# Graph attention on one core: attention three steps behind the scores, Y's first bank one step later, scores first in the last group

## The edit

The attention of a step follows three steps behind its scores instead of two (`LAG`), and everything behind it moves with it: the normalization by head, the split of the attention's result, its transposing, the store. Y's first bank moves from step 4 to step 5, and V's first bank from 5 to 4. Both banks of Y then use the same PSUM bank, so that Y's second bank waits until VectorE has summed the first (`y_summed`), except for the last group's, which use one each. In the last group TensorE makes the scores of the next step ahead of the attention.

```diff
-    TASKS = ((Q, 0), (Q, 1), (K, 0), (K, 1), (Y, 0), (V, 0), (V, 1), (Y, 1))
+    TASKS = ((Q, 0), (Q, 1), (K, 0), (K, 1), (V, 0), (Y, 0), (V, 1), (Y, 1))
+    LAG = 3
...
+    def y_bank_of(g, b):
+        return b if isinstance(g, int) and g == LAST else bank_of(Y, b)
...                                                              # SP, group
-                    if s == 2 and at_least(g, 1):
-                        turn_attn(g - 1, 0)
-                    if s == 2 and at_least(g, 2):
-                        store(g - 2, 1)
-                    if s == 5 and at_least(g, 1):
-                        turn_attn(g - 1, 1)
-                    if s == 7 and at_least(g, 1):
-                        store(g - 1, 0)
+                    if s in (1, 4) and at_least(g, 1):
+                        turn_attn(g - 1, s // 4)
+                    if s in (0, 2) and at_least(g, 2):
+                        store(g - 2, s // 2)
...                                                              # ScalarE, group
+                    if s in (0, 4) and at_least(g, 1):
+                        high_part_attn(g - 1, s // 4)
...
-                    if s == 3 and at_least(g, 1):
-                        high_part_attn(g - 1, 1)
...
-                    if s == 7:
-                        high_part_attn(g, 0)
...                                                              # VectorE, group
+                    if s in (1, 4) and at_least(g, 1):
+                        low_part_attn(g - 1, s // 4)
...
-                    before, slot = back(g, s, 3)
+                    before, slot = back(g, s, LAG + 1)
...
-                    if s == 1 and at_least(g, 1):
-                        low_part_attn(g - 1, 0)
-                    if s == 4 and at_least(g, 1):
-                        low_part_attn(g - 1, 1)
-                    if s == 5 and at_least(g, 1):
+                    if s == 6 and at_least(g, 1):
                         y_and_moments(g - 1, 0, nxt)
...                                                              # VectorE, behind the groups
             low_part_probs(LAST, SLOTS - 1)
+            head_norm(LAST, SLOTS - 4)
+            low_part_attn(LAST, 0)
+            y_and_moments(LAST - 1, 1, 1 - LAST % 2)
             head_norm(LAST, SLOTS - 3)
-            y_and_moments(LAST - 1, 1, 1 - LAST % 2)
-            low_part_attn(LAST, 0)
...                                                              # TensorE, step_bank, Y
-                    if has_next(g):
-                        pe.wait_ge(split_out, split_no(g + 1, *TASKS[s - 2]) + 1)
-                    elif i == 0:
-                        pe.wait_ge(split_out, split_no(g, V, 1) + 1)
+                    if i == 1:
+                        pe.wait_ge(y_summed, batch(g - 1, 0) + 1)
+                    elif has_next(g):
+                        pe.wait_ge(split_out, split_no(g + 1, K, 1) + 1)
...                                                              # TensorE, group
-                    before, slot = back(g, s, 2)
+                    before, slot = back(g, s, LAG)
+                    if not has_next(g) and s < SLOTS - 1:
+                        scores(g, s + 1, par)
                     if exists(before):
-                        attend(before, slot, par if s >= 2 else nxt)
-                    if s < SLOTS - 1:
-                        scores(g, s + 1, par)
-                    elif has_next(g):
-                        scores(g + 1, 0, nxt)
+                        attend(before, slot, par if s >= LAG else nxt)
+                    if has_next(g):
+                        if s < SLOTS - 1:
+                            scores(g, s + 1, par)
+                        else:
+                            scores(g + 1, 0, nxt)
...                                                              # TensorE, behind the groups
+            attend(LAST, SLOTS - 3, LAST % 2)
             attend(LAST, SLOTS - 2, LAST % 2)
-            pe.wait_ge(y_summed, batch(LAST - 1, 0) + 1)
+
             y_bank(LAST, 0)
```

More of the change, by code:

```diff
@@ L309, in _ @@
             turn_probs(LAST, SLOTS - 1)
+            store(LAST - 1, 0)
             turn_attn(LAST, 0)
@@ L351, in group @@
                         residual(g, 1, par, k)
-                    if s in (3, 5) and has_x_next2(g):
-                        low_part_x(pool, g + 2, (s - 3) // 2, par)
-                    if s == 6 and at_least(g, 1):
+                    if s in (3, 6) and has_x_next2(g):
+                        low_part_x(pool, g + 2, (s - 3) // 3, par)
+                    if s == 7 and at_least(g, 1):
                         normalize(g - 1, 0)
@@ L428, in group @@
                     high_part_probs(g, s)
-                    if s == 3 and at_least(g, 1):
-                        high_part_attn(g - 1, 1)
-                    if s in (2, 4) and has_x_next2(g):
-                        high_part_x(g + 2, (s - 2) // 2, par)
-                    if s == 7:
-                        high_part_attn(g, 0)
+                    if s in (2, 5) and has_x_next2(g):
+                        high_part_x(g + 2, (s - 2) // 3, par)
             for h in range(2):
@@ L455, in _ @@
             all_groups(act, group)
+            high_part_attn(LAST, 0)
             high_part_attn(LAST, 1)
@@ L521, in y_and_moments @@
                     dve.wait_ge(stored[b], 16 * g)
-                dve.scalar_tensor_tensor(out=y[b][:], in0=proj_ps[bank_of(Y, b)][:], scalar=1.0 / (UP * UP),
+                dve.scalar_tensor_tensor(out=y[b][:], in0=proj_ps[y_bank_of(g, b)][:], scalar=1.0 / (UP * UP),
                                          in1=x_res[:, par, b], op0=ALU.mult, op1=ALU.add).then_inc(y_summed, 1)
@@ L648, in y_bank @@
                 pe.wait_ge(a_turned[b], 16 * (g + 1))
-                dst = proj_ps[bank_of(Y, b)]
+                dst = proj_ps[y_bank_of(g, b)]
                 for ki in range(KC):
@@ L676, in step_bank @@
                     pe.wait_ge(x_lo_done, x_half_no(g + 2, 0))
-                if s == 0 or s == 1 and not at_least(g, 2):
-                    pe.wait_ge(split_out, split_no(g, V, s if not at_least(g, 1) else 1 - s) + 1)
-                elif s == 1:
+                if s >= 2:
+                    pe.wait_ge(split_out, split_no(g + 1, *TASKS[s - 2]) + 1)
+                elif not at_least(g, 1):
+                    pe.wait_ge(split_out, split_no(g, V, s) + 1)
+                elif s == 0:
+                    pe.wait_ge(split_out, split_no(g, V, 1) + 1)
+                elif at_least(g, 2):
                     pe.wait_ge(y_summed, batch(g - 2, 1) + 1)
-                elif s == 6 and at_least(g, 1):
-                    pe.wait_ge(y_summed, batch(g - 1, 0) + 1)
                 else:
-                    pe.wait_ge(split_out, split_no(g + 1, *TASKS[s - 2 if s < 6 else 2]) + 1)
+                    pe.wait_ge(split_out, split_no(g, K, 1) + 1)
                 split_bank(g + 1, kind, i, nxt)
```

## What the kernel has to compute

```python
# x (64, 128, 512) f32, adj (64, 128, 128) int32; 16 heads of 32
q, k, v = heads(x @ Wq + bq), heads(x @ Wk + bk), heads(x @ Wv + bv)
scores = einsum('bhqd,bhkd->bhqk', q, k) * (1 / sqrt(32))
scores = where(adj[:, None] == 0, -inf, scores)
attn = softmax(scores, axis=-1)
out = einsum('bhqk,bhkd->bhqd', attn, v)          # heads joined to (b, s, 512)
h = x + (out @ Wo + bo)
return (h - mean(h)) / sqrt(var(h) + 1e-5)
```

## The kernel as it stood

| what | value |
|---|---|
| median of 3 runs | 970.38 us |
| lowest, highest | 966.47, 970.94 us |
| the profiled execution | 969.65 us |
| its span in the profile | 967.9 us |
| TensorE (PE) busy | 884.4 us, 91% of the span |
| VectorE (DVE) busy | 824.4 us, 85% |
| ScalarE (ACT) busy | 686.0 us, 71% |
| GpSimd (POOL) busy | 274.1 us, 28% |
| mean granted TensorE clock | 0.975 |

### Profiler output for the unedited kernel

One profiled execution on the slowest core, in us unless ns is written; L12 is line 12 of the kernel. 1 busy time (PEld: TensorE's weight loads), 2 busy tenths in 40 slices (PEclk: granted clock), 3 DMA queues, 4 the chain that ended last, 5 costly groups with the idle time before them and its releaser, 6 DMA issues.

```text
span 967.9 us, 34884 instructions
## 1 busy us (share of the span) xinstructions
PE 884.4 (91%) x11784; PEld 606.3 (63%) x11784; DVE 824.4 (85%) x3449; ACT 686.0 (71%) x1745; POOL 274.1 (28%) x386
## 2 busy tenths in 40 slices
PE   6899989999999999999999999999999999999654
PEld 4666556666666666666666666666666666666321
DVE  5778888998999898889998889989999989998851
ACT  5766777777777777777777777777777777777640
POOL 0212233332323333232333323233232323322211
PEclk9999999999999999999999999999999999999876
DMA  7376777776667777666676766677676667667551
GB/s 283 62 135 127 138 151 160 166 159 146 145 141 157 161 164 160 147 145 141 155 166 158 167 146 141 144 156 162 157 168 147 147 140 157 157 157 148 94 119 50
DMA packets 362287, 143.33 MB, mean 148 GB/s; under 512 B 340752, under 2 KB 344848, under 8 KB 361872
## 3 DMA queue, kind: packets, MB, share of 16 engines
q1 hardware_dynamic: 362256, 142.93, 66.6%
HBM read 42.21 MB, written 16.78 MB: 61 GB/s over the span
## 4 chain that ended last, share of the span: by engine, by line
PE 36%; DVE 28%; DMA 19%; issue 10%; SPq 5%; DVEq 1%; ACT 0%; POOL 0%; POOLq 0%
PE proj_ps L610 29%; DMA aT<-a_pair 13%; DVE masked L496 9%; DVE p_pair L483 8%; DMA pT<-p_pair 6%; SPq L253 5%; PE score_ps L610 4%; PE av_ps L610 4%; DVE stats L525 2%; DVE y L522 2%; DVE qT_lo L476 2%; DVE a_pair L462 1%; DVE kT_lo L476 1%; DVE minus_max L496 1%; DVE inv_sum L505 1%
## 5 line engine op out<-in xcount | busy, mean ns | idle before, releaser
L410 ACT ACTIVATE probs<-masked,minus_max 128x128 f32<-128x128 f32 x1024 | 326.8, 390 | 215.1 <-DVE minus_max L496 212.6
L496 DVE CUSTOM_DVE_ANT_0 masked<-score_ps,mask 128x128 f32<-128x128 f32 x1024 | 236.2, 286 | 83.5 <-PE score_ps L610 75.2
L610 PE MATMUL proj_ps<-wo_hi,aT 128*128 128x512 f16 x512 | 169.1, 392 | 30.3 <-DMA aT<-a_pair 27.3
L483 DVE SCALAR_TENSOR_TENSOR p_pair<-probs,p_pair 128x512 f16<-128x512 f32 x256 | 195.0, 762 | 1.1 <-ACT p_pair L420 1.0
L420 ACT ACTIVATE p_pair<-probs 128x512 f16<-128x512 f32 x256 | 161.3, 630 | 24.9 <-DMA pT<-p_pair 10.5
L610 PEld LDWEIGHTS av_ps<-v_parts,pT 128*128 128x128 f16 x3072 | 111.2, 96 | 76.3 <-DMA pT<-p_pair 25.4
L610 PE MATMUL proj_ps<-xT_hi,wq_hi 128*128 128x256 f16 x512 | 141.6, 276 | 10.9 <-DVE wq_lo L579 8.3
L610 PE MATMUL av_ps<-v_parts,pT 128*128 128x33 f16 (+1 forms) x3072 | 117.1, 177 | 33.6 <-DMA pT<-p_pair 31.2
L225 POOL TENSOR_TENSOR xT_lo<-xT_raw,xT_hi 128x512 f16<-128x512 f32 x60 | 73.6, 1227 | 246.2 <-ACT xT_hi L373 246.2
L610 PE MATMUL proj_ps<-xT_hi,wk_hi 128*128 128x256 f16 x512 | 140.2, 274 | 1.2 <-DVE qT_lo L476 1.0
L610 PE MATMUL proj_ps<-xT_lo,wq_hi 128*128 128x256 f16 x512 | 141.0, 275 | 0.0
(11 more groups left out here) (58 smaller groups left out, 1538.9 us busy)
## 6 DMA issues: line engine op xcount, KB each, us to landing
xT_raw<-x_cols SPq DMA_DIRECT2D x32, 512.0 KB, 4.0
x_in<-x_rows SPq DMA_DIRECT2D x32, 512.0 KB, 3.7
out<-y SPq DMA_DIRECT2D x64, 256.0 KB, 2.2
adj_in<-adj SPq DMA_DIRECT2D x32, 128.0 KB, 2.3
pT<-p_pair SPq DMA_TRANSPOSE x256, 3.1
w_land<-weights SPq DMA_DIRECT2D x2, 1024.0 KB, 7.9
w_land<-weights SPq DMA_DIRECT2D x4, 256.0 KB, 6.1
x_res<-weights SPq DMA_DIRECT2D x1, 1024.0 KB, 10.0
```

The costliest lines, as they stand in the source:

```text
L410: ins = act.activation(probs[s % 2][:, j * S:(j + 1) * S], masked[s % 2][:, j], ACT.Exp, bias=minus_max[s % 2][:, j:j + 1], scale=-1.0)
L483: dve.scalar_tensor_tensor(out=p_pair[s % 2][:, HW:2 * HW], in0=probs[s % 2][:], scalar=P_UP, in1=p_pair[s % 2][:, 0:HW], op0=ALU.mult, op ...
L496: ins = dve.tensor_tensor_reduce(masked[s % 2][:, j], score_ps[j][:, s % HC], mask[par][:, s // KC], -EXP_SCALE, 3.0e38, ALU.add, ALU.min, ...
L610: return pe.matmul(dst, lhsT, rhs, start=first, stop=last)
```

## On the chip

The kernel now needs 1.2% less time.

The changed kernel takes 957.71 us (median of 4 runs, 956.85 to 958.54) against 969.13 us before (966.47 to 970.94, a fourth run now with the three of 970.38 us): the ratio is 0.9884, 95% interval 0.9856 to 0.9912, or 11.4 us less.

A forecast was written before the change was run, and what follows sets the result against it. The prediction took TensorE to bound the long middle, busy 28.70 of 30 us. Gains of 18 (middle), 9 (end) and 3 us (first groups) sum to 30, less 3 for VectorE's new waits: 943 us, range 929 to 960.

The forecast's parts named there:

- the count of 18 us in the long middle: Between 105 and 890 us: TensorE's 24.5 us of waits for transposing DMAs nearly go, 18 us of them counted as gain.
- The end: Last group: scores first opens the chain of waits, TensorE's slow clock stays; 9 of 27.4 us gained.
- The first groups: In the first groups the attention waits 6.7 us; 3 us of them go.
- The rival for a slower kernel: Y's second bank waits for VectorE's sum, 1.5 us in each of 30 groups, 45 us: 985 us; slower by over 0.5%: 0.07.

## Review

### Why the prediction was right in direction and too large

The forecast was 943 us, a gain of 27 us; the kernel became 11.4 us faster, 957.7 us.

**The main cause of the gain is the end, and it came with the third step of distance between scores and attention.** Behind the last group's mask the span shrank from 61.6 to 51.8 us. With the distance kept and the last group's old order put back, the kernel took 958.7 us, almost as fast; with the new order alone and two steps of distance, 966.9 us against 967.9 before, no measurable change. Before, four transposes of the attention's result, each with one of Y's banks behind it, stood one after another in the chain of work that ended last; with the distance two were left there, under the old order as under the new. At the old order TensorE's end waits for the probabilities' transpose fell from 15.3 to 5.2 us and for the attention's result from 12.1 to 8.9 us. The distance comes with Y's first bank one step later and a new order of VectorE's and SP's work; these were not taken apart. Nor was TensorE's clock: its busy time in this stretch fell by 4.4 us, from 28.5 to 24.1, for nearly the same matmuls, at a mean granted clock of 0.67 before and 0.73 after (1 is full speed). How much of the 9.8 us that gave, and why the clock was higher, stays open.

**The step that failed was the count of 18 us in the long middle.** The forecast reasoned that the waits for transposes, 24.5 us, would nearly go since the distance grew, and that VectorE would give part of it back: it counted 18 of the 24.5 us and took 3 more off its sum. The first half held: both waits went to zero. The price was mis-sized: 27.5 us of waits for VectorE replaced them, and a group went from 28.14 to 28.08 us, 1.5 us over 25 groups. VectorE was 90% busy on average, and the forecast read this as slack for a group. But its work is uneven: from step 6 to step 1 the chain of waits stays on it for 14.3 us, after which TensorE needs 13.7 us for its steps 2 to 5 before VectorE can begin again, and 14.3 and 13.7 make 28. The change moved the sum and statistics of the first graph from step 5 to step 6, into that run. That this run binds is shown by shortening it: when the statistics were cut to 64 columns, about 0.5 us less twice a group, the changed kernel fell to 936.3 us, 21.4 us less, and the group to 27.39 us. The same cut in the kernel before brought 8.6 us, so VectorE binds more after the change than before it.

**The middle's near zero also rests on a place in VectorE's list** that the forecast did not price. The change moved the low part of the attention's result ahead of the projection bank's low part in steps 1 and 4. With it put back in both, the kernel took 970.9 us: the end stayed as short, 51.7 us, but a group took 28.56 us, more than before. Put back in step 1 alone it gave 956.8 us, the same as the change, so it is step 4's place that is worth the 14 us. Without it the change would have won nothing.

**The end was forecast at 9 us and gave 9.8, but the number was met by luck.** The forecast had the scores-first order open the chain; it was the distance; and the clock, which the forecast took to stay slow, was higher there. The order turns the wait for a transpose into one for VectorE's maximum (0.8 to 9.8 us when done alone).

**The first groups** were to give 3 us. The 6.7 us of waits for transposes went there too, but 7.5 us of waits for VectorE came, and by the sixth mask 0.7 us was left. That is less than two executions can differ by: in the kernel with the new order of the last group alone, whose first groups are those of before, the sixth mask stood 1.8 us earlier than before.

**The rival for a slower kernel**, Y's second bank waiting for VectorE's sum of the first at 1.5 us a group, did not come about: that wait does not occur between 105 and 890 us and is 0.8 us once at the end. It lies near, though: with the low part of the attention's result put back in steps 1 and 4, the sum became a wait of 10.0 us over 34 times.

### What to carry to other kernels

A wait that goes away on the busiest engine is worth only the distance to the next ring, that is, to the next loop in which two engines wait for each other. Before counting it, follow the other engines' work step by step through one period and add the longest unbroken run on the second engine to what the first must do before that run can begin again: here 14.3 and 13.7 us gave 28 us, while the average shares of TensorE and VectorE, 96% and 90%, promised room. This sum was read off the changed kernel's trace afterwards; for the kernel before, a ring drawn in the same way forecast 13 to 18 us for the shorter statistics, and 8.6 us came. So test the bound before moving anything: shorten one instruction in the suspected run, even if the kernel then leaves part of its work out, and see whether the period follows.

### What the runs showed of the hardware

The same VectorE instruction (`a_pair`, 128x512 to f16, both inputs in SBUF) took 683 to 689 ns in all of its 54 executions in the changed kernel between 105 and 865 us. With its step-1 half put back behind the projection bank's low part, the 27 that began while GpSimd was at work on a 128x512 tile took about 1.3 us (up to 1312 ns), and the other 27 about 0.7 us; the kernel before shows the same two halves. In the changed kernel GpSimd pays instead: its normalization took 1.31 us where it began, at 488.14 us, inside VectorE's `p_pair` (487.61 us, 0.69 us long) and ahead of `a_pair`, and 0.79 us alone. The Trainium skill, page "SBUF — State Buffer", section "SBUF: two separate sides", says that a VectorE instruction with two SBUF inputs and a GpSimd instruction that reads SBUF need the same pair of ports under an exclusive lock, so that the one that starts first holds it for its whole length and the other blocks. The trace agrees: the 1.30 us instruction began at 488.19 us, inside GpSimd's, and ended at 489.49 us, 0.55 us behind the end of GpSimd's at 488.94 us. So a change of place in VectorE's list can change an instruction's own length by 0.6 us, as much as the move of that instruction was hoped to win.
